# LayerNorm of the projection stage: from ScalarE behind the Q/K burst to GpSimd ahead of it

### What does this kernel compute?

```python
def _layernorm(x, axis=-1, eps=1e-5):
    m = jnp.mean(x, axis=axis, keepdims=True)
    v = jnp.var(x, axis=axis, keepdims=True)
    return (x - m) / jnp.sqrt(v + eps)
...
    q = jnp.einsum('bnd,kd->bnk', x, Wq)
    k = jnp.einsum('bnd,kd->bnk', x, Wk)
    v = jnp.einsum('bnd,vd->bnv', x, Wv)
    scores = jnp.einsum('bqk,bnk->bqn', q, k) / jnp.sqrt(jnp.float32(dk))
    ...
    probs = jax.nn.softmax(scores, axis=-1)
    context = jnp.einsum('bqn,bnv->bqv', probs, v)
...
    x = x + _L0_attn_ref(_layernorm(x, axis=-1), L0_attn_Wq, L0_attn_Wk, L0_attn_Wv)
    x = x + _L0_ffn_ref(_layernorm(x, axis=-1), L0_ffn_w1, L0_ffn_b1, L0_ffn_w2, L0_ffn_b2, L0_ffn_centroids, L0_ffn_w_route)
```

### What does the change do?

In the projection stage alone, the normalisation of each tile is issued on GpSimd as a multiply and an add with the same two per-row factors, where ScalarE had an activation. The waits that named its ScalarE semaphore name GpSimd's. Ln and Exp on ScalarE, the small VectorE operations and the normalisation of pair g + 1 are issued ahead of the Q/K burst of pair g, where they came behind it. The first load of the attention stage also waits for the last normalisation.

```diff
                     if t >= 2:
-                        sync.wait_ge(sAc.h, xln_done[t - 2])
+                        sync.wait_ge(sGp.h, xln_done[t - 2])
...
                     if g >= 2:
-                        v.wait_ge(sAc.h, xln_done[2 * (g - 2) + 1])
+                        v.wait_ge(sGp.h, xln_done[2 * (g - 2) + 1])
...
-                def a1_s2(s, g=g, sb=sb):
-                    s.wait_ge(sVe.h, V["negmr_%d" % g])
+                def a1_s2(gp, g=g, sb=sb):
+                    gp.wait_ge(sVe.h, V["negmr_%d" % g])
                     for tl in range(2):
                         t = 2 * g + tl
                         if t >= 2:
-                            s.wait_ge(sPe.h, tr_done[t - 2])
-                        xln_done[t] = sAc.inc(
-                            s.activation(xln[:, t % 2, :], xbuf[:, t % 2, :],
-                                         AF.Identity,
-                                         bias=stt[:, sb + 14 + tl:sb + 15 + tl],
-                                         scale=stt[:, sb + 12 + tl:sb + 13 + tl]))
-                blk.scalar(a1_s2)
+                            gp.wait_ge(sPe.h, tr_done[t - 2])
+                        xln_done[t] = sGp.inc(
+                            gp.tensor_scalar(xln[:, t % 2, :], xbuf[:, t % 2, :],
+                                             stt[:, sb + 12 + tl:sb + 13 + tl],
+                                             stt[:, sb + 14 + tl:sb + 15 + tl],
+                                             ALU.mult, ALU.add))
+                blk.gpsimd(a1_s2)
 
             def emit_a1_trx(t):
                 def a1_pe_t(pe, t=t):
-                    pe.wait_ge(sAc.h, xln_done[t])
+                    pe.wait_ge(sGp.h, xln_done[t])
...
                 if g >= 1:
                     emit_a1_vburst(g - 1)
-                emit_a1_qkburst(g)
                 if 2 * g + 2 < NT:
                     emit_a1_head_s1(g + 1)
                     emit_a1_head_v2(g + 1)
                     emit_a1_head_s2(g + 1)
+                emit_a1_qkburst(g)
             emit_a1_vburst(15)
...
                         sync.wait_ge(sVe.h, a1_last_ev)
+                        sync.wait_ge(sGp.h, xln_done[NT - 1])
                         sync.wait_ge(sSp.h, qspill[15])
```

### What did one profiled run look like?

The page is one execution under the profiler, slowest core; times in us unless marked ns, Lnnn a source line. Parts: engine busy times, 40 slices in busy tenths (PEclk is TensorE's granted clock), DMA queues, the critical chain, the costliest instruction groups (busy, mean ns, idle before and its releaser), DMA issues.

```text
span 2249.6 us, 32733 instructions; the slowest of 8 cores (2242.3 to 2249.6 us)
## 1 busy us (share of the span) xinstructions
PE 1912.5 (85%) x12322; PEld 1139.3 (51%) x12448; DVE 638.1 (28%) x1606; ACT 533.9 (24%) x1172; POOL 126.8 (6%) x161
## 2 busy tenths in 40 slices
PE   3888888865768879898963889999999999999998
PEld 2666666632323434344432645566666555566663
DVE  2222222225463261414151212212222222212220
ACT  1343333321111212121201411222222122222220
POOL 0000000001110010101021000000000000000000
PEclk9999999987779999999996989999999999999999
DMA  8211211122231130202029921011111111101110
GB/s 151 67 57 58 68 63 57 39 71 98 89 113 66 47 113 24 89 24 89 10 69 189 170 64 47 22 36 48 38 48 48 47 48 48 29 29 48 38 38 38
DMA packets 41164, 142.81 MB, mean 63 GB/s; under 512 B 4114, under 2 KB 4114, under 8 KB 37938
## 3 DMA queue, kind: packets, MB, share of 16 engines
q0 software_dynamic: 25552, 73.42, 13.3%
q1 hardware_dynamic: 15458, 67.28, 9.4%
HBM read 113.44 MB, written 50.33 MB: 73 GB/s over the span
## 4 chain that ended last, share of the span: by engine, by line
PE 75%; DVE 8%; DMA 7%; issue 5%; ACT 2%; another core or an unknown queue 1%; POOL 1%; DVEq 0%; ACTq 0%; SPq 0%; POOLq 0%
PE ph L947 21%; PE psc L587 10%; PE pout L858 10%; PE pqk L394 10%; PE pout L856 9%; PE pv L355 6%; DMA x_scr<-x2b 3%; PE pctx L637 3%; PE pctx L639 3%; DVE x2b L660 2%; DMA arena<-w1s 2%; DMA wqkv<-wkT 2%; DVE stt L663 1%; DVE xr L664 1%; ACT xln L319 1%
## 5 line engine op out<-in xcount | busy, mean ns | idle before, releaser
L947 PE MATMUL ph<-ln2Tg,arena 128*128 128x256 bf16 x4096 | 488.0, 284 | 38.3 <-DMA arena<-w1s 34.1
L947 PEld LDWEIGHTS ph<-ln2Tg,arena 128*128 128x128 bf16 x4096 | 386.0, 101 | 141.9 <-issue 46.2
L967 ACT ACTIVATE hT<-ph,b_s 128x256 bf16<-128x256 f32 x512 | 242.3, 473 | 757.6 <-PE ph L947 756.9
L858 PE MATMUL pout<-arena,hT 128*128 128x512 bf16 x1024 | 389.1, 380 | 13.8 <-DMA b_s<-b 11.4
L856 PE MATMUL pout<-arena,hT 128*128 128x512 bf16 x976 | 371.0, 380 | 0.0
L587 PE MATMUL psc<-qbuf,arena 128*128 128x512 bf16 x1127 | 269.4, 400 | 38.6 <-ACT probsT L600 29.8
L976 DVE TENSOR_TENSOR hT<-hT,gbc 128x256 bf16<-128x256 bf16 x512 | 149.6, 292 | 373.5 <-ACT hT L967 373.5
L394 PE MATMUL pqk<-xlnT,wqkv 128*128 128x256 bf16 x2048 | 230.4, 275 | 10.7 <-DMA wqkv<-wkT 7.1
L637 PE MATMUL pctx<-arena,probsT 128*128 128x512 bf16 x504 | 200.9, 399 | 37.5 <-DVE x2b L660 37.5
L639 PE MATMUL pctx<-arena,probsT 128*128 128x512 bf16 x515 | 207.1, 402 | 21.4 <-DVE x2b L660 20.0
L394 PEld LDWEIGHTS pqk<-xlnT,wqkv 128*128 128x128 bf16 x2048 | 201.8, 99 | 40.0 <-issue 11.5
(11 more groups left out here) (95 smaller groups left out, 1027.6 us busy)
## 6 DMA issues: line engine op xcount, KB each, us to landing
xbuf<-x SPq DMA_DIRECT2D x32, 512.0 KB, 4.0
xr<-x SPq DMA_DIRECT2D x32, 512.0 KB, 3.5
x_scr<-x2b POOLq DMA_DIRECT2D x32, 512.0 KB, 3.7
x2g<-x_scr SPq DMA_DIRECT2D x16, 1024.0 KB, 7.0
out<-outsb POOLq DMA_DIRECT2D x32, 512.0 KB, 2.9
qt_scr<-qstage POOLq DMA_DIRECT2D x16, 512.0 KB, 3.8
qbuf<-qt_scr SPq DMA_DIRECT2D x8, 1024.0 KB, 6.5
ln2t_scr<-ln2Ts POOLq DMA_DIRECT2D x32, 256.0 KB, 3.2
```

Of the source, the lines that this page charges most:

```text
L858: pe.matmul(pout[tl][:, 512:1024], lhs, arena[:, b + 512:b + 1024], start=(hc == 0), stop=False)
L947: mm = pe.matmul(ph[hc % 2][:, 0:256], arena[:, kd * 4096 + hc * 128: kd * 4096 + hc * 128 + 128], ln2Tg[:, gc % 2, kd, :], start=(kd == 0 ...
L967: s.activation(hT[:, gc % 2, hc, :], ph[hc % 2][:, 0:256], AF.Gelu, bias=b1s[:, hc:hc + 1]))
```

### How long did it take before?

| | before |
|---|---|
| time, median of 4 runs | 2251.2 us |
| lowest and highest run | 2249.11 and 2432.81 us |
| the profiled execution | 2251.19 us |
| span of the profile, slowest core | 2249.6 us |
| spans of all cores | 2242.3 to 2249.6 us |
| PE busy | 1912.5 us (85%) |
| DVE busy | 638.1 us (28%) |
| ACT busy | 533.9 us (24%) |
| POOL busy | 126.8 us (6%) |
| mean granted TensorE clock, this core | 0.925 |

### Did it help?

Change in run time: -3.2%.

| | before | after |
|---|---|---|
| time, median | 2250.22 us (10 runs) | 2177.26 us (7 runs) |
| lowest and highest | 2248.11 and 2484.21 us | 2175.57 and 2184.02 us |
| ratio, 95% interval | | 0.9682 [0.967, 0.9694] |
| span of the profile, slowest core | 2249.6 us | 2175.5 us |
| start of the last V burst, in the profile | 466.44 us | 395.24 us |

Of this, 71.2 us are won by the start of the last V burst (466.44 - 395.24, on the slowest core of each; the means of the eight cores differ by 70.9 us); what follows that stage is the same program, but for one more wait.

What follows compares the result with a forecast made beforehand. TensorE was taken to set the projection stage's time. Waits 50, V bursts 19 and transposes 4, less 7 for ScalarE, made 66 us: 2251 - 66 = 2185 us, with 2174 to 2204 us for 8 times in 10.

Steps and rivals of the forecast that it cites:

- The wait: Transposes in the projection stage: fourteen full waits of 3.04 + 0.53 us for normalised tiles go, 50 us won.
- The clock: Behind each wait: granted clock stays up, about 1.3 us on 15 V bursts, 19 us, and some 4 us on transposes.
- The price on ScalarE: Start of each Q/K burst: two small operations precede the first Q/K evacuation, costing about 0.5 us a pair, 7 us.
- GpSimd's time: Normalisation on GpSimd: 5 us or more a tile, kernel ends near 2280 us; chance of a slower kernel 0.03.
- The first pair: Start of the projection stage: the first pair may still wait for Wv, so little is added there.

### Why was the prediction right?

The time (2177.26 us against 2185 us forecast) and the reasons hold. The main cause is shown: in each of 14 pairs of token tiles the projection stage lost TensorE's wait for normalised tiles, 3.9 us of the 27.34 us that a pair took, and with it a low clock behind the wait, another 1.7 us. The last V burst of the stage starts 71.2 us earlier, and the ratio puts the whole at about 72 us.

**Both halves of the change are needed.** The forecast said that ScalarE's queue was the obstacle and that GpSimd had time to spare. Moving the work ahead of the Q/K burst but leaving it on ScalarE changed a wait of 3.04 us for the tiles into one of 3.21 us for the first Q/K evacuation, and won about 12 us (2236.9 against 2249.1 us, lowest runs). Moving it to GpSimd but leaving it behind the burst left 52.1 us of waits in the stage, against 50.0 us before, and won nothing. Together they leave 3.2 us of waits in the 14 pairs.

**The wait, forecast at 50 us (3.04 + 0.53 us in 14 pairs): right, and a little short.** Those are the times in which the trace has no matmul at all. From start to start the two waits cost 3.19 + 0.69 us, 54 us in 14 pairs. The 0.22 us that the timeline before shows as idle ahead of V is none: one matmul record is missing there.

**The clock, forecast at 19 us on V and 4 us on the transposes: right in the sum, and now separated.** In the old kernel the granted clock in the 4 us that hold the start of V was 0.57, between the levels of 1.2 and 2.4 GHz; in the 2 us from 253 it was 0.50. Ahead of it TensorE stood idle for 3.04 us, did 8 transposes, stood idle for 0.53 us and did 8 more. With useless matmuls in most of the wait, and nothing else changed, the clock stayed at 1.00, and transposes and V together took 8.48 us in place of 10.16. That is 1.68 us a pair, 23.5 us in 14 pairs, against the 23 of the forecast. The agreement is in part luck: the forecast counted 15 bursts where 14 gained, and it took its 1.3 us from V bursts with 31 of 32 matmuls on record. How the 1.68 us divide between V and the transposes differs from core to core (in the pair around 250 us the second eight transposes took 0.61 us on cores 4 and 5 and 1.01 us on cores 3 and 7), so 19 and 4 can't be judged one by one. The page TensorE: Matmul & The Clock Gate of the Trainium skill, section Part 1, says that the array is gated to 1.2 GHz when it has been idle and gets 2.4 GHz when busy; these traces agree, with 0.50 of full speed behind the wait and 1.00 where the wait is filled or gone.

**The price on ScalarE, forecast at 7 us (0.5 us a pair): right in kind, 2 us too high.** Ln and Exp in front of the first Q/K evacuation leave TensorE idle for 0.20 to 0.21 us a pair, 3.2 us in all; from start to start the Q/K burst takes 14.34 us in place of 13.99, which makes 5 us. The forecast put 0.6 us of ScalarE time between the end of the V evacuation and the Q/K evacuation. In the trace the V evacuation ends at 249.51 (248.50 + 1.01), Ln starts at 249.40, and the first Q/K evacuation at 249.84: 0.33 us, since Ln starts before the V evacuation has ended and the Q/K evacuation before Exp has. The page ScalarE: Activation LUTs of the Trainium skill, section What ACT_TABLE_LOAD costs, says that activations issued back to back overlap by about 93 ns. Here a copy out of PSUM and the activation behind it overlap by 0.11 us (249.40 against 249.51), which agrees.

**GpSimd's time, the strongest way to a slower kernel: did not come.** A tile took 1185 ns, against 1233 ns on ScalarE, both were done 9.5 us early, and even with each normalisation executed twice the lowest run was 2174.28 us. The GPSIMD Engine Reference of the Trainium skill, section Engine selection, calls operations with one input roughly line-rate there. 1185 ns for 1024 elements a partition is in keeping with it, though no run here has the operation on VectorE.

**The first pair, forecast to add little: it lost a little.** ScalarE's Ln for the second pair now stands ahead of the first Q burst's evacuations and waits for x tiles that arrive among the weights. TensorE stood still 10.68 us in that burst, where it was 7.14 us before, but the V weights were the later limit: the Q/K burst of the second pair started at 70.83 in place of 69.30 us, 1.5 us later. The means of the eight cores differ by 1.4 us, while the cores of one kernel differ by up to 3.8 us among themselves, so the size of this term is not firm.

The terms as measured: 54 for the waits and 23.5 for the clock, less 5 for ScalarE, less 1.5 at the start, make 71 us by the last V burst, where the traces have 71.2. The forecast made 66: 4 us too little for the waits, 2 us too much for ScalarE and nothing for the start.

### What carries over to other kernels?

When work sits behind a burst in an in-order queue, moving it earlier helps only if its new place delays nothing that the burst needs: put the long part on an engine whose queue is empty and leave only short parts in front. Price a periodic wait of TensorE with what follows it: here the 3.9 us that the waits cost a pair carried another 1.7 us of slow clock. Matmuls without use in the wait separate the two by one run. Before fearing a slower engine, find its slack: here it was 9.5 us for 2.4 us of work. And count the matmuls of a row before its gap is called idle: 31 where the program has 32 means a record is missing.

### What did the runs show of the hardware that was not expected?

In these traces idle time that was cut short cost no clock, though it did not vanish. With matmuls in the wait TensorE still stood idle for 0.46 and 0.52 us a pair, around 8 transposes, and the clock stayed at 1.00.

The same wait does not always bring the low clock. Before, with 3.04 and 0.53 us of idle around 8 transposes, transposes and V took 9.8 to 10.3 us in each of these 14 pairs on each of the eight cores, where 8.48 us is what they take at full clock. With one wait of 3.21 us inside the Q/K burst, behind 1.91 us of Q/K matmuls and a full V burst, the slower burst came in 83 of 112 cases (14.05 us for the part behind the wait, clock 0.52 in its first 2 us), and in 29 the clock stayed at 1.00 (12.39 us). The x tiles were being loaded in either case (DMA share 0.75 and 0.92). What decides between the two is not shown.

GpSimd wrote a 128x1024 tile, scaled and shifted from float32 to bf16, in 1185 ns, as fast as ScalarE's 1233 ns.
